# A first layer in split reduced-precision products, and the first attention steps' projections set between the last batch's adapter steps

## The diff under test

Layer 0: `x` comes as two blocks of 512 tokens. `aw` (A and Wr side by side, 136 columns), `x`, `w0`, `b0` and the turned gated rank rows are split into high and low parts, and all products become three fp32r products. The logits and the rank rows are made together per batch, with the tokens as the rows of the result (96 products of 136 columns); the gates then scale the rank rows directly, which are turned by TensorE afterwards. VectorE makes the rotary angles and tables between the residual additions and after them, where it made them first. The scratch store of the tables follows them.

Hand-over to attention: `project_kv(0)` is put before the end of the last `down`; the remaining projections, turns and scores of step 0, and `project_kv(1)`, are put between the last batch's `turn_td`, `low_rank_down`, `turn_x2`, `adapter` and `turn_x3`, with other PSUM banks, other places in memory for some tiles and an earlier load of the first rotary table. The orders on ScalarE, VectorE and GpSimd follow.

```diff
-            pe.wait_ge(l0_small_loaded, 32)
-            for hf in range(2):
-                pe.wait_ge(x_loaded[hf], 16)
-                for b in range(4 * hf, 4 * hf + 4):
-                    for k in range(KD):
-                        mm = pe.matmul(ps[:, 6, b * E:(b + 1) * E], xa[:, k, b * T:(b + 1) * T], wr[:, k],
-                                       start=k == 0, stop=k == KD - 1)
...
-                for k in range(KD):
-                    mm = pe.matmul(ps[:, hf], a0[:, k], xa[:, k, hf * HALF:(hf + 1) * HALF],
-                                   start=k == 0, stop=k == KD - 1)
...
+            def rank_and_logits(b):
+                pe.wait_ge(x_high, b // 2 + 1)
+                to = ps[:, b // ROW, b % ROW * AW:(b % ROW + 1) * AW]
+                cols = slice(b % 4 * T, (b % 4 + 1) * T)
+                for k in range(KD):
+                    pe.matmul(to, xh[:, b // 4, k, cols], aw_h[:, k], start=k == 0, stop=False)
+                    pe.matmul(to, xh[:, b // 4, k, cols], aw_l[:, k], start=False, stop=False)
+                pe.wait_ge(x_low, b // 2 + 1)
+                for k in range(KD):
+                    mm = pe.matmul(to, xl[:, b // 4, k, cols], aw_h[:, k], start=False, stop=k == KD - 1)
...
+            for b in range(NB):
+                rank_and_logits(b)
+            for n in range(3):
+                base(n)
             pe.wait_ge(consts_ready, 1)
...
+            turn_h(0)
+            turn_h(1)
+            base(3)
+            pe.wait_ge(b0_low, 1)
+            for n in range(4):
+                low_rank(n)
+            for n in range(4, 2 * KD):
                 base(n)
                 low_rank(n)
...
             for b in range(2, NB):
                 down(b, 0, 2)
                 turn_td(b - 1)
                 turn_x3(b - 2)
                 down(b, 2, 4)
                 low_rank_down(b - 1)
                 down(b, 4, 7)
                 turn_x2(b - 1)
+                if b == NB - 1:
+                    project_kv(0, 0, 0)
                 down(b, 7, FT)
                 adapter(b - 1)
             turn_td(NB - 1)
-            turn_x3(NB - 2)
-            low_rank_down(NB - 1)
-            turn_x2(NB - 1)
-            adapter(NB - 1)
-            turn_x3(NB - 1)
-            pe.wait_ge(x3_low, NB)
-            project_kv(0, 0, 0)
             project_q(0, 0, 0, 0, 0, KD)
+            low_rank_down(NB - 1)
+            project_kv(1, 1)
+            turn_x2(NB - 1)
+            turn_x3(NB - 2)
             turn_q(0, 0)
             turn_k(0)
+            adapter(NB - 1)
             project_q(0, 0, 1, 0, 0, KD)
+            score(0, 0, 0, 0, 0)
+            score(0, 0, 0, 0, 1)
+            turn_x3(NB - 1)
+            score(0, 0, 0, 0, 2)
             turn_q(0, 1)
-            project_kv(1, 1)
-            for h in range(REP):
-                score(0, 0, 0, 0, h)
+            score(0, 0, 0, 0, 3)
...
+            for n in range(4):
+                add_l0(n)
+            angles(0)
+            add_l0(4)
+            angles(1)
+            add_l0(5)
+            fill_tables(0)
+            add_l0(6)
+            add_l0(7)
+            split_x1(0)
+            split_x1(1)
+            fill_tables(1)
```

More of the change, by code:

```diff
@@ L30 @@
 DW = D + 2 * R
+AW = E * R + E
+ROW = 3
 PAIRS, COPIES = NB // 2, 3
@@ L130, in build @@
     junk = ar.take("junk", [P, 2, DH], BF16)
+    x_last = [Region(r_arena + at_x * KB, 4 * KB).take(f"x_last{i}", [P, 2, KD, T], F32R) for i, at_x in enumerate((10, 18))]
+    turn_first = Region(r_arena + 16 * KB, 2 * KB).take("turn_first", [P, 4, DH])
     ov = Region(r_xa, 16 * KB)
@@ L136, in build @@
     part_sk = ov.take("part_sk", [P, HB, DH])
+    vn_h, vn_l = ([ov.take(f"vn_{n}0", [P, HB, DH], F32R)] for n in "hl")
     ov = Region(r_rope, 16 * KB)
+    q_h, q_l = ([ov.take(f"q_{n}0", [P, REP, T], F32R)] for n in "hl")
     turn = [ov.take(f"turn{i}", [P, 4, DH]) for i in range(2)]
-    q_h, q_l = ([ov.take(f"q_{n}{i}", [P, REP, T], F32R) for i in range(2)] for n in "hl")
-    vn_h, vn_l = ([ov.take(f"vn_{n}{i}", [P, HB, DH], F32R) for i in range(2)] for n in "hl")
+    for n, tiles in (("h", q_h), ("l", q_l)):
+        tiles.append(ov.take(f"q_{n}1", [P, REP, T], F32R))
+    ov = Region(r_rope + 14 * KB, 2 * KB)
+    for n, tiles in (("h", vn_h), ("l", vn_l)):
+        tiles.append(ov.take(f"vn_{n}1", [P, HB, DH], F32R))
     ov = Region(r_xb, 16 * KB)
@@ L144, in build, with raw_and_low @@
     v_h, v_l = ([ov.take(f"v_{n}{i}", [P, CACHED // P, DH], F32R) for i in range(2)] for n in "hl")
+    xh = Region(r_acc, 16 * KB).take("xh", [P, 2, KD, HALF], F32R)
+    xl = Region(r_rope, 16 * KB).take("xl", [P, 2, KD, HALF], F32R)
+    w0_h = Region(r_w + 32 * KB, 8 * KB).take("w0_h", [P, KD, D], F32R)
     z = Region(r_w1, 40 * KB)
[L148 to L154, removed]
+    def raw_and_low(name, shape):
+        at_raw = z.at
+        return z.take(name, shape), Region(at_raw, z.at - at_raw).take(f"{name}_l", shape, F32R)
+    w0, w0_l = raw_and_low("w0", [P, KD, D])
+    b0, b0_l = raw_and_low("b0", [P, D])
+    aw, aw_l = raw_and_low("aw", [P, KD, AW])
+    b0_h, aw_h = z.take("b0_h", [P, D], F32R), z.take("aw_h", [P, KD, AW], F32R)
+    h_gated = z.take("h_gated", [P, NB, E * R])
+    ht_h, ht_l = (z.take(f"ht_{n}", [P, NT], F32R) for n in "hl")
     ang, turns, red = (z.take(n, [P, NB, DH // 2]) for n in ("ang", "turns", "red"))
-    trig = z.take("trig", [P, 2, NB, DH // 2])
+    trig = Region(r_w, 4 * KB).take("trig", [P, 2, NB, DH // 2])
     norm_w = z.take("norm_w", [P, 2, DH])
@@ L211, in build @@
     y = Region(r_kv + 4 * KB, 8 * KB)
-    x2_h, x2_l = (y.take(f"x2_{n}", [P, KD, T], F32R) for n in "hl")
+    x2_h, x2_l = ([y.take(f"x2_{n}", [P, KD, T], F32R)] * (NB - 1) for n in "hl")
+    x2_last = Region(r_arena, 4 * KB)
+    for n, tiles in (("h", x2_h), ("l", x2_l)):
+        tiles.append(x2_last.take(f"x2_last_{n}", [P, KD, T], F32R))
     x_split = y.take("x_split", [P, 2, KD, T], F32R)
@@ L358, in split_tokens, with x3_bank, is_step, kv_bank @@
         def split_tokens(b):
-            return x_hl[b] if b < 2 else x_split
+            return x_hl[b] if b < 2 else x_split if b < NB - 2 else x_last[b - (NB - 2)]
+        def x3_bank(b):
+            return 5 if b < NB - 2 else 4
+        def is_step(m, n):
+            return isinstance(m, int) and m == n
+        def kv_bank(m):
+            return 1 if is_step(m, 1) else PJ
+        def q_bank(m, s):
+            return 3 if is_step(m, 0) and s == 0 else PT[1]
+        def turn_of(m, par):
+            return turn_first if is_step(m, 0) else turn[par]
         def more(n, ahead):
@@ L377, in splits @@
             return SPLITS.get((phase, s), ((), (), (), ()))
+        BASE = (5, 6, 7, 4, 1, 2, 5, 6)
+        H_TURNED = (3, 0)
         def pair_cols(q):
@@ L493, in load_step @@
                 sp.dma_start(turn[par][:], turn_dram[ds(b, 1)].rearrange("o p f d -> (o p) f d")).then_inc(turn_loaded[par], 16)
-                if not (isinstance(m, int) and m < 1):
+                if not is_step(m, 1):
                     load_cache(m, par)
-            load_step(0, 0)
-            load_weights(sp, W_O[0], 0)
+            sp.wait_ge(l2_out, NB - 1)
+            for i in range(2):
+                sp.wait_ge(x3_stored[i], 16 * (NB // 2 - 1))
+            load_cache(1, 1)
             sp.wait_ge(l2_out, NB)
+            load_step(1, 1)
             load_weights(sp, W_O[1], 0)
-            for i in range(2):
-                sp.wait_ge(x3_stored[i], 16 * NB // 2)
-            load_step(1, 1)
             with sp.Fori(1, STEPS // 2) as c:
@@ L604, in load_tokens @@
                                ).then_inc(x3_loaded[par], 16)
+            rstd_k(0)
             low_k(0, 0, 0)
-            low_k(0, 0, 1)
-            rstd_k(0)
             sine_q(0, 0, 0)
             rstd_q(0, 0)
+            low_k(0, 0, 1)
+            low_v(0, 0, 0)
             sine_q(0, 0, 1)
             rstd_q(0, 1)
-            low_v(0, 0, 0)
-            for i in range(2):
-                pool.wait_ge(x3_stored[i], 16 * NB // 2)
             for h in range(REP):
                 scale_probs(0, 0, h)
+            for i in range(2):
+                pool.wait_ge(x3_stored[i], 16 * (NB // 2 - 1))
+            pool.wait_ge(x3_last, 32)
             LOADS = {(-2, 1, 0): W_KV, (-2, 1, 2): W_Q[0], (-2, 0, 2): W_Q[1], (-1, 0, 1): W_O[0], (0, 1, 1): W_O[1]}
@@ L696, in base @@
             def base(n):
                 hf, o = n // KD, n % KD
-                wait(pe, x1_ready, n - 1)
+                if n in (4, 5):
+                    pe.wait_ge(gated_ready, 1)
+                wait(pe, x1_ready, n - 5)
                 for k in range(KD):
-                    pe.matmul(ps[:, 4 + n % 2], w0[:, k, o * P:(o + 1) * P], xa[:, k, hf * HALF:(hf + 1) * HALF],
-                              start=k == 0, stop=False)
+                    if n == 0:
+                        pe.wait_ge(w0_low, k + 1)
```

(197 more changed lines are left out.)

239 lines of the change are left out of this document (103 added, 136 removed).

## The computation

```python
x = x + L0(x)   # x @ W.T + 2 * sum_e gate_e * (x @ A_e.T) @ B_e.T, gates: softmax of the top 2 of 8 logits x @ Wr.T + 5*onehot(lang)
x = x + L1(x)   # gated MLP 512 -> 1376 -> 512 with a rank-16 adapter per batch
x = x + L2(x)   # x[b] @ weight[adapter_ids[b]].T, one 512x512 matrix per batch
x = x + L3(x)   # attention: 32 query heads, 8 key heads, RMS norm and rotary turn, 512 cached keys and 128 new ones
```

## Baseline

| what | value |
|---|---|
| time, median of 3 runs | 1453.08 us |
| the profiled execution's own time | 1450.57 us |
| its span | 1448.8 us |
| TensorE busy | 1399.7 us (97%) |
| VectorE busy | 965.4 us (67%) |
| ScalarE busy | 849.5 us (59%) |
| GpSimd busy | 617.9 us (43%) |
| TensorE busy, 310 to 315 us / 315 to 320 us | 3.26 of 5.00 / 1.71 of 5.00, granted clock 1.00 / 0.68 |
| TensorE busy, 330 to 340 us / 340 to 345 us | 5.21 of 10.00 / 1.01 of 5.00, granted clock 0.97 / 0.57 |
| TensorE busy, 400 to 550 us | all of it, granted clock 1.00 |

### Its profile

One profiled execution on the slowest core, in us unless ns is written; L12 is line 12 of the kernel. 1 busy time (PEld: TensorE's weight loads), 2 busy tenths in 40 slices (PEclk: granted clock), 3 DMA queues, 4 the chain that ended last, 5 costly groups with the idle time before them and its releaser, 6 DMA issues. The chain is left out here.

```text
span 1448.8 us, 31626 instructions
## 1 busy us (share of the span) xinstructions
PE 1399.7 (97%) x7360; PEld 1159.1 (80%) x7360; DVE 965.4 (67%) x2052; ACT 849.5 (59%) x2178; POOL 617.9 (43%) x782
## 2 busy tenths in 40 slices
PE   7999999986899999999999999999999999999997
PEld 4488889974688888888888888788888888888885
DVE  5254455663766777877667678776776877766674
ACT  1123234344666666777666667766666777666664
POOL 2000000003455555665555555555555665555552
PEclk9999999997999999999999999999999999999999
DMA  7532214442122222331222233222212432222210
GB/s 210 165 109 75 76 51 167 161 165 83 43 53 59 53 52 82 112 113 52 54 66 58 53 111 115 83 54 54 59 51 72 124 112 54 55 54 68 53 55 15
DMA packets 133641, 119.62 MB, mean 83 GB/s; under 512 B 87225, under 2 KB 112954, under 8 KB 130826
## 3 DMA queue, kind: packets, MB, share of 16 engines
q1 hardware_dynamic: 120794, 80.24, 20.0%
q0 software_dynamic: 7408, 31.63, 7.0%
q10 hardware_dynamic: 5312, 6.29, 1.2%
HBM read 109.70 MB, written 12.71 MB: 84 GB/s over the span
## 5 line engine op out<-in xcount | busy, mean ns | idle before, releaser
L584 POOL TENSOR_SCALAR prob<-prob,rden 128x640 f32<-128x640 f32 x256 | 212.2, 834 | 244.2 <-DVE rden L1749 243.9
L1295 ACT CAST pt_h<-ps 128x512 fp32r<-128x512 f32 x320 | 184.3, 587 | 222.8 <-PE ps L953 222.1
L1755 DVE TENSOR_TENSOR pt_l<-ps,pt_h 128x512 fp32r<-128x512 f32 x320 | 217.0, 688 | 129.8 <-ACT pt_h L1295 129.3
L1289 ACT ACTIVATE prob<-ps,negmax 128x640 f32<-128x640 f32 x256 | 205.6, 804 | 59.8 <-DVE negmax L1744 57.8
L1744 DVE CUSTOM_DVE_ANT_0 ps<-ps,mask,rs_q 128x640 f32<-128x640 f32 x256 | 226.6, 886 | 20.5 <-PE ps L939 17.8
L591 POOL TENSOR_TENSOR k_l<-kc,k_h 128x512 fp32r<-128x512 f32 x64 | 83.1, 1300 | 358.0 <-ACT k_h L1301 357.9
L953 PE MATMUL ps<-ident,prob 128*128 128x128 f32 x1280 | 182.0, 272 | 0.0
L953 PEld LDWEIGHTS ps<-ident,prob 128*128 128x128 f32 x1280 | 153.7, 140 | 25.5 <-POOL prob L584 0.6
L743 PE MATMUL ps<-w_h,x_hl 128*128 128x512 f32 x384 | 161.4, 420 | 6.3 <-DVE w_l L1642 3.5
L745 PE MATMUL ps<-w_h,x_hl 128*128 128x512 f32 x384 | 152.8, 398 | 0.0
L744 PE MATMUL ps<-w_l,x_hl 128*128 128x512 f32 x384 | 152.3, 397 | 0.0
(11 more groups left out here) (224 smaller groups left out, 3196.7 us busy)
## 6 DMA issues: line engine op xcount, KB each, us to landing
kc<-in_k_cache SPq DMA_DIRECT2D x512, 32.0 KB, 1.8
vc<-in_v_cache SPq DMA_DIRECT2D x512, 32.0 KB, 1.7
x_hl<-x_scratch POOLq DMA_DIRECT2D x30, 512.0 KB, 3.8
w_raw<-in_w SPq DMA_DIRECT2D x8, 1024.0 KB, 5.0
turn<-turn_scratch SPq DMA_DIRECT2D x32, 256.0 KB, 2.6
w_raw<-in_wq POOLq DMA_DIRECT2D x6, 1024.0 KB, 6.0
w_raw<-in_wo POOLq DMA_DIRECT2D x6, 1024.0 KB, 5.5
w_gu<-in_w_gu SPq DMA_DIRECT2D x11, 512.0 KB, 3.6
```

The source lines that it names most:

```text
L584: pool.tensor_scalar(prob[s][:, h], prob[s][:, h], rden[:, s, h:h + 1], 1.0, ALU.mult, ALU.mult).then_inc(prob_ready, 1)
L1289: act_e.activation(prob[s][:, h], s_ps[:, h % 2, 0:KEYS], ACT.Exp, bias=negmax[:, s, h:h + 1], scale=-1.0, accum_out=den[:, s, h:h + 1]).t ...
L1295: act_e.copy(pt_h[(s + t) % 2][:], ps[:, PT[t % 2]]).then_inc(pt_high, 1)
L1755: dve.tensor_tensor(pt_l[x][:], ps[:, PT[t % 2]], pt_h[x][:].bitcast(F32), ALU.subtract).then_inc(pt_low, 1)
```

## A guess before measuring

TensorE was taken to set the time, never idle from 400 us on. About 10 us from the first layer plus 20 us from the hand-over make 30 us less, 1423 us, range 1412 to 1436 us.

## On the chip

Change in run time: -1.6%.

The changed kernel takes 1428.78 us (median of 4 runs, 1427.76 to 1431.31), the kernel before 1452.89 us (4 runs, 1451.08 to 1455.38): 24.1 us less, ratio 0.9844, 95% interval 0.9826 to 0.9861. The profiled execution's span is 1427.6 us, against 1448.8 us.

The account below looks back on a forecast made before the run.

Parts of the forecast that it names:

- the hand-over to attention: Last batches to attention's start: interleaved projections fill the waits of the low-rank and adapter chain, saving about 20 us.
- a wait of 1.5 us for the second query weights' split: Hand-over, new order walked through with old durations: a wait of about 1.5 us for this split stays.
- about 5 us in the scores' chain: Hand-over: some 5 us of waiting stay in the scores' chain of mask, exponential and squares.
- The first score of attention's second group: Hand-over: this score comes some 30 us after the seventh adapter, whose end moves 2.8 us later.
- the first layer was to end 10 us earlier: First layer: the end of layer 0, at 67.51 us before, comes about 10 us earlier.
- The price of the narrow products: First layer, logits and rank rows: 96 products of 136 columns take 13 us, between 6 and 22, replacing 18.9 us.
- Layer 1's preparation on VectorE then just keeps up: Start of layer 1: VectorE's preparation just keeps up with layer 0 ending about 10 us earlier.
- The splits at the start: Start of the first layer: splitting into high and low parts adds 2 us.
- The 3 us by which VectorE's angles should hold back the last addition: End of the first layer: VectorE's angles, now between the additions, delay the last addition by some 3 us.
- The 8 us for the 40 wide products: First layer, after logits and rank rows: 40 plain products of 0.90 us save about 0.2 us each as trios, 8 us.
- never idle: From 400 us on TensorE never idles, so what the two changed stretches give back is kept to the end.
- The feared loss: Both stretches: slow short fp32r products and longer in-order VectorE and ScalarE chains give back 30 us, 1460 us; slower 0.03.

## Looking back

### Why the prediction was right about the total and wrong about the first layer

The prediction was 1423 us, 30 us less, in a range of 1412 to 1436 us; 1428.78 us were measured, 24.1 us less.

**The main cause of the gain is the hand-over to attention**, as predicted. With it alone, and the first layer as before, the kernel took 1431.7 us against 1451.0 us, ratio 0.985; with the new first layer alone it took 1448.8 us, ratio 0.998. The two traces put the hand-over at 20.8 us. The prediction had priced it at about 20 us, naming a wait of 1.5 us for the second query weights' split (1.45 us in the trace) and about 5 us in the scores' chain (the waits there are 0.74, 3.47 and 0.56 us, 4.8 us in all). That the total fits so closely is in part luck. The first score of attention's second group was to come some 30 us after the seventh batch's adapter and came 25.5 us after it, which alone would have made the gain 24.4 us; and from that score to the first attention result, where no change was forecast, the new kernel takes 24.0 us against 20.5 us, because products run at the lower clock after the 3.47 us wait.

**It is first the waits and then the clock.** Between the seventh of the eight batches' adapter and the first attention result TensorE sat idle for 24.2 us before and for 8.6 us after. Before, the granted clock fell to 0.57 in the middle of it and some 37 wide products started every 0.43 us instead of every 0.23 us; after, this is left in two short stretches. With the old order kept and the waits filled with products whose result nobody uses, the kernel took 1444.0 us instead of 1451.0 us, and the stretch was 6.8 us shorter: so much came back by keeping the clock up, and about 14 us are left for the new order, whose useful work fills the waits.

**The step that failed: the first layer was to end 10 us earlier and pass all of it on.** It ended 6.1 us earlier and passed on 4.0 us. Two terms did the damage.

- *The price of the narrow products.* The 96 products of 136 columns for logits and rank rows were taken at 13 us, between bounds of 6 and 22 us. They took 20.5 us, 0.21 us each, more than the 18.9 us of the plain products that they replaced. TensorE was at the lower level, 1.2 GHz, through all of them, by the distance of starts: the wide products right after them started every 0.43 us for another 2.6 us and then every 0.23 us. With TensorE busy on wide products while it waited for `x`, the same 96 took 10.7 us, 0.11 us each. The Trainium skill ("TensorE: Matmul & The Clock Gate", "Back-to-back issue gap") puts the distance of two products at the columns divided by 1.2 GHz at the lower level, an estimated 427 ns for 512 columns; the trace's 0.43 us agrees. For 136 columns the same rule gives an estimated 113 ns; the trace has 0.21 us, and the measurement decides. What the other half is was not tried; from 20 to 30 us TensorE's weight loads are busy in 10.00 of the 10.00 us, 49 loads for 49 products.
- *The start of layer 1.* "Layer 1's preparation on VectorE then just keeps up" was wrong by 2 us. The old kernel issued the stores of its rotary tables from 27.0 to 31.7 us, where they stood ahead of ScalarE's part of the gates; TensorE waited 1.8 us for the gates' chain there, and how much of that the stores caused was not tried. The new one makes the tables last, and the four stores' issue held ScalarE from 68.2 to 73.3 us, ahead of the splits of layer 1's first weights; VectorE and TensorE waited. With the stores issued behind these splits the waits vanished and 5.8 instead of 4.0 us reached the batches; that kernel took 1426.8 us, a difference that the time alone does not show beyond its noise.

Other terms missed too, and hid part of this. The terms with a price add up to 18.9 - 13 - 2 + 8 - 3 = 8.9 us, and the trace has 18.9 - 20.5 - 0.3 + 8.0 - 0 = 6.1 us:

- The splits at the start were taken at 2 us, and the first product started only 0.3 us later (10.23 against 9.96 us).
- The 3 us by which VectorE's angles should hold back the last addition were not seen. Layer 1 waited 0.78 us for that addition, as before, and just as long in the kernel in which TensorE reached it 9.9 us earlier; in both, VectorE itself waited 0.4 us for TensorE there.
- The 8 us for the 40 wide products came out, but not as worked out. By the distance of starts four plain ones took 3.43 us and a trio 0.69 us, so the trios gave about 6.9 us at the higher clock; the first six products, at the lower one, took 1.2 us of it back, and 1.8 us came from TensorE's waits for the gates' chain, which the prediction took for hidden but did not price. The rest is at the edges.

Nor was TensorE "never idle" from 400 us on: its waits there add up to about 9 us in the old kernel, and part of the lead was lost on the way (below).

The two errors don't add to 10 us that were there for the taking. With cheap narrow products layer 0 ended 9.9 us earlier still, but only 2.1 us of it were left at the start of the batches (3.4 us at the first attention result), because TensorE then waited 5.8 us for layer 1's weights and ran at the lower clock after the wait, another 2 us. The load of these weights was there at 68.9 us and that of the adapter rows at 72.9 us. SyncE issued the first at 61.1 us, right behind its 24 copies of adapter rows; what the tables' stores, in flight at the same time, added was not tried.

The feared loss, narrow products so slow that both stretches stall, did not come: even at the lower clock they cost only 1.6 us more than the old ones.

### What to carry to other kernels

Where one stage ends in a chain of small dependent steps, the next stage's first large products are good filler, and walking through the new order of every engine with the old durations finds the waits that stay: 1.5 and 5 us were forecast here, 1.45 and 4.8 us measured. What such a walk leaves out is the clock after a wait, which cost 3.6 us here. A new form of a product is priced at the clock of the place where it stands, and at the start of a kernel that was the lower one here. And whoever moves work to a later place moves its DMA issue too: look at which engine's queue issues it, and what stands behind it there: at the new place it cost 2 us here.

### What the runs showed that was not expected

The profile's granted clock reads 1.00 from 10 to 30 us in the changed kernel, though the narrow products there start every 0.21 us, and every 0.11 us in the kernel with 16 wide products run ahead of them; at the start of a kernel the distance of starts is the safer sign. The old kernel has it too: the 32 records of the logits' plain products take 7.0 us for the first half of the tokens, from 9.96 us on, and 3.6 us for the second half, as its timeline has it:

```profile
21.83 3.63 PE L687 MATMUL ps<-wr,x_even 128*128 128x8 f32 x32
```

In the profiled pair the lead shrinks from 24.9 to 21.2 us late in the kernel, 2.7 us of it near 817 us and about 1 us near 1099 us. Timeline of TensorE in the changed kernel there:

```profile
816.85 0.49 PE L982 MATMUL ps<-k_h,q_h 128*128 128x512 f32 x1 [2.01 <-issue]
...
1098.99 0.50 PE L732 MATMUL ps<-w_h,x_hl 128*128 128x512 f32 x1 [0.81 <-DVE acc L1852]
```

The first wait is for nothing that the profile shows; the kernel before has one of 0.9 us at the same point. After the longer one the granted clock falls to 0.77 (819 to 825 us). The second wait is not there in the kernel before. Both losses go with the new first layer: all four traced kernels that have it lose 1.3 to 2.7 us of their lead at the first place and about 1 us at the second, and the two with the old first layer (the hand-over alone, and the old kernel with its waits filled) gain 0.4 to 0.5 us at the first and lose nothing at the second. So the new first layer, 2.1 us ahead at the batches where it was built alone, ended 0.7 us behind the kernel before in that pair of executions, though by the medians it is 2.2 us faster. Each kernel was traced once, and why a change in the first layer shows hundreds of us later stays open.
